# Reordering the middle stage between attention and experts: shared-expert products set between routing steps and slot-table batches, two buffers for the normalized rows

## The chip, the cores and the metric

The kernel runs on one core of a Trainium2 chip. The metric is device microseconds of one execution. Engines are TensorE (PE in the profile), VectorE (DVE), ScalarE (ACT), GpSimd (POOL) and SyncE (SP), which only issues DMAs. Each runs its own list of instructions in the order written; semaphores alone tie the lists together, so that a waiting instruction holds everything behind it on its engine.

## The reference

One transformer layer on 2 x 1024 tokens of width 512, all in float32: an adaptive layer norm, linear attention with 16 heads, a residual; then a second adaptive layer norm, a router, and a mixture of 32 experts (4 per token) with one shared expert that takes every token.

```python
h = _layernorm(x) * (1 + ca) + sa
x = x + ga * attention(h)
h = _layernorm(x) * (1 + cb) + sb            # "h2" in the kernel
scores = jnp.sqrt(jax.nn.softplus(h @ router_w.T))
_, idx = jax.lax.top_k(scores + expert_bias, 4)
probs = chosen scores, divided by their sum
out = sum over e of probs[:, e] * swiglu(h, gate_w[e], up_w[e], down_w[e])
out = out + swiglu(h, shared_gate_w, shared_up_w, shared_down_w)
x = x + gb * out
# swiglu(h, wg, wu, wd) = (silu(clip(h @ wg.T)) * clip(h @ wu.T)) @ wd.T, clip at -7 and 7
```

## The kernel before, in words

The 2048 tokens are 16 tiles of 128 rows (NT), in four groups of four tiles (NG, GT). The kernel has five stages.

1. Attention: normalization, projections, and the two small state matrices, group by group.
2. The attention output, tile by tile (TensorE's loop at line 884, VectorE's at 1270). Behind it comes, group by group, the second normalization: VectorE's `row_stats` (1244) and `row_norm` (1256), ScalarE's `std` (538), and GpSimd's `h2_row` (439) with the scale and shift. For the last two tiles VectorE does this itself (1319 to 1324). The rows stand in the buffer `xn`, which holds one group. SyncE stores each group to DRAM (345 to 352). `row_norm` for the next group waits until the group ahead has been transposed and its store has landed (1262 to 1264).
3. The middle stage, around which the change lies. For each group the router runs `router_logits` (864): parts 0 and 1 transpose the group's rows, which ScalarE copies out (`h_transposed`, 603), part 2 is the logits' product (line 873), which ScalarE copies to the one buffer `lgT` (613), and part 3 transposes them back (879). ScalarE's `score_parts` (615: absolute value, exponential, logarithm) and VectorE's `softplus` (1215) give the scores, ScalarE's `score` (626) takes the square root, VectorE's `choose` (1230) takes the best experts, GpSimd's `select` (446) sums the choices. The shared expert runs `shared_in` (910): four products of 3.5 us, two halves each of gate and up; VectorE's `shared_clip` (1330), ScalarE's `shared_silu` (657), VectorE's `shared_gate` (1342); `shared_out` (915), eight matmul steps, whose rows ScalarE or VectorE copies out (`shared_rows`, 663 and 1351) and SyncE stores (376 to 381). A copy of row t waits for the store of row t - 2. When all groups are selected, TensorE's `prefix` (925) counts slots, VectorE's `probs` (1359) and `places` (1369) turn them into places, and `slot_table` (VectorE 1393, TensorE 942) builds the table of tokens per slot in eight batches with two buffers; `tile_tables` (1418) says which expert each tile has.
4. The expert loop: about 80 tiles of 128 slots. GpSimd gathers the rows, TensorE multiplies with the tile's expert in two parts (high and low) of float32, GpSimd scatters the sums. Expert weights come in a ring of four places in `w_big`; experts 0 and 1 are loaded at 185 us, experts 2 and 3 from SyncE's lines 347 to 350.
5. The two sums are added, gated and stored.

The order of stage 3 is written out by hand: each engine walks the same list `ORDER` (257) and does its own part of each entry. Ahead of the list stand, outside it, group 2's logits (TensorE 907), the end of group 1's and all of group 2's scoring (ScalarE 649 to 655, VectorE 1325 to 1328), and group 3's normalization (VectorE 1316 to 1324).

```python
ORDER = [("in", 0), ("logits", NG - 1), ("out", 0), ("in", 1), ("prefix", 0), ("out", 1), ("in", 2), ("out", 2),
         ("table", 0), ("in", 3), ("first", 0), ("out", 3)]
```

Here "in" g and "out" g are the input and output products of the shared expert for group g, and "first" is what the first expert tile needs: the first gather, its transposes, and the first weight splits.

Of the kernel before, what the change touches and what calls it, by code (L numbers as in the profile page):

```python
# [21 lines left out]
P = 128  # L22
# [3 lines left out]
GT = 4  # L26
# [28 lines left out]
def layer(nc, x, wq, wk, wv, wo, router, bias, gate, up, down, sgate, sup, sdown, c, wmod, out):  # L55
    with ExitStack() as ctx:
# [92 lines left out]
        xn = work[:, 2 * C * GC:3 * C * GC].rearrange("p (t n) -> p t n", t=GT)  # L149
        te = scratch[:, 0:2 * D].rearrange("p (b n) -> p b n", b=2)  # L150
# [68 lines left out]
        h2_ready, h2_stored = sem("h2_ready"), sem("h2_stored")  # L219
# [33 lines left out]
        for g in range(NG):  # L253
            for m in range(2 * IC):
                number["SG", g, m] = len(number)

        ORDER = [("in", 0), ("logits", NG - 1), ("out", 0), ("in", 1), ("prefix", 0), ("out", 1), ("in", 2), ("out", 2),
                 ("table", 0), ("in", 3), ("first", 0), ("out", 3)]
# [22 lines left out]
        H2_AT = {GT * g + 7 + n: (GT * g + 2 * n, GT * g + 2 * n + 1) for g in range(NG - 1) for n in range(2)}  # L281

# [4 lines left out]
        def _(sp):  # L287
# [57 lines left out]
            for g in range(NG):  # L345
                if g == NG - 1:
                    sp.wait_ge(prod_done, number["wo", NT - 1] + 1)
                    for e in range(RING // 2, RING):
                        load_in(e, e)
                        load_down(e, e)  # L350
                sp.wait_ge(h2_ready, GT * (g + 1))
                sp.dma_start(h2_v[:, GT * g:GT * (g + 1), :], xn).then_inc(h2_stored, 16)
# [20 lines left out]
            for s in range(RING):  # L373
                note_arrival(0, s)
            acc_v = [a[0:TOK, :].rearrange("(t p) d -> p t d", p=P) for a in acc_dram]
            for t in range(NT):
                if t == GT:
                    sp.wait_ge(probs_ready, 1)
                    sp.dma_start(h2_dram[:, D:WX].rearrange("(t p) e -> p t e", p=P), rt[:, 5]).then_inc(probs_stored, 16)
                sp.wait_ge(sy_read, t + 1)  # L380
                sp.dma_start(acc_v[0][:, t, :], srow[:, t % 2, :]).then_inc(sums_begun[t % 2], 16)
            sp.wait_ge(tables_ready, 1)
# [19 lines left out]
        def _(pool):  # L402
# [36 lines left out]
            def h2_row(t):  # L439

                j = t % GT
                pool.wait_ge(xn_ready, NT + t + 1)
                link(pool.tensor_tensor(xn[:, j, :], xn[:, j, :], modrow[:, t // (T // P), ROWS.index(CB), :], ALU.mult))
                pool.tensor_tensor(xn[:, j, :], xn[:, j, :], modrow[:, t // (T // P), ROWS.index(SB), :], ALU.add).then_inc(h2_ready, 1)
# [37 lines left out]

            for kind, g in ORDER:
                if kind == "logits":
                    for n in range(NG // 2 - 1, NG):
                        select(n)
                if kind == "first":

                    pool.wait_ge(probs_stored, 16)
                    for u in range(2):  # L490
                        fetch(u, None, u)
# [42 lines left out]
        def _(sc):  # L534
# [115 lines left out]
            for n in range(2):  # L650
                h_transposed(NG // 2, n)
            score(NG // 2 - 1)
            h_transposed(NG // 2, 2)
            score_parts(NG // 2)
            score(NG // 2)

            def shared_silu(g):
                for m in range(IC):
                    n = IC * g + m
                    sc.wait_ge(clip_ready, n + 1)  # L660
                    sc.activation(te[:, n % 2, :], te[:, n % 2, :], ACT.Silu).then_inc(silu_ready, 1)
# [19 lines left out]

            for kind, g in ORDER:
                if kind == "in":
                    shared_silu(g)
                if kind == "logits":
                    for n in range(3):
                        h_transposed(g, n)
                    score_parts(g)
                    score(g)
                if kind == "first":  # L690
                    x_high(0, 0, first=True)

                    sc.wait_ge(route_over, 1)
                    sc.wait_ge(probs_stored, 16)
                    sc.wait_ge(prod_done, number["SG", NG - 1, 2 * IC - 1] + 1)
                    for e in range(AHEAD):
                        sc.wait_ge(arrived, 2 * e + 2)
                        for at, n in SPLIT:
                            split_hi(e, e * EW, at, n)
                if kind == "out" and g < NG - 1:  # L700
                    shared_rows(g)

# [64 lines left out]
        def _(pe):  # L767
# [96 lines left out]
            def router_logits(g, n):  # L864

                if n < 2:
                    pe.wait_ge(h2_ready, GT * (g + 1))
                    for m in (2 * n, 2 * n + 1):
                        transposes(tnum["h", g, m], [xn[:, j, m * P:(m + 1) * P] for j in range(GT)])
# [37 lines left out]
            for n in range(4):  # L907
                router_logits(NG // 2, n)

            def shared_in(g):  # L910
                for m in range(2 * IC):
# [30 lines left out]
            def slot_table():  # L942

                for b in range(BATCHES):
                    pe.wait_ge(batch_ready, b + 1)
# [17 lines left out]
            for kind, g in ORDER:  # L963
                if kind == "in":
                    shared_in(g)
                if kind == "logits":
                    for n in range(4):
                        router_logits(g, n)
                if kind == "out":
                    shared_out(g)  # L970
                if kind == "prefix":
                    prefix()
                if kind == "table":
                    tiles_experts()
                    slot_table()
                if kind == "first":
                    pe.wait_ge(slots_ready, 1)
                    transpose_x(0, 0, 0, 0, first=True)
                    pe.wait_ge(tables_ready, 1)
                    pairs = pe.value_load(tend_i[0:1, NE:NE + 1], min_val=TOK * K // P // 2 - 2, max_val=MAXT // 2 - 2) + 2  # L980
                    quads = pe.value_load(tend_i[0:1, NE + 1:NE + 2], min_val=TOK * K // P // 4 - 1, max_val=MAXT // 4 - 1) + 1
                    now = expert_of(0)

# [96 lines left out]
        def _(ve):  # L1080
# [236 lines left out]
            for t in range(NT - GT, NT):  # L1317
                row_norm(t)
            for t in range(OWN_H2, NT):

                b, j = t // (T // P), t % GT
                ve.wait_ge(xn_ready, NT + t + 1)
                link(ve.tensor_tensor(xn[:, j, :], xn[:, j, :], modrow[:, b, ROWS.index(CB), :], ALU.mult))
# [268 lines left out]
```

## Time and profile before

| what | value |
|---|---|
| runs shown | 882.67, 885.17, 885.79 us, median 885.17 |
| the profiled execution, its own time | 880.95 us |
| its span, first to last instruction | 879.2 us |
| busy share of the span: PE, DVE, ACT, POOL | 87%, 63%, 43%, 37% |
| mean granted clock of TensorE | 0.953 of full speed (2.4 GHz); the lower level, 1.2 GHz, is 0.50 |
| chain that ended last, by engine | PE 58%, DMA 14%, DVE 13%, POOL 4%, ACT 3% |

Times in the rows are counted from the span's start. In a timeline each row has its start, its length, the engine, the line of the kernel, the operation, what is written and read, and in brackets how long the engine sat idle ahead of it and what released it; rows of one kind that follow one another are merged (x16), and a float32 matmul counts as two instructions. In a row of windows the busy time of each engine comes with its count of instructions.

### The profile page before, as it was taken

The numbers are of one execution on the slowest core, as the hardware profiler recorded it, in microseconds if no ns is written. First come the engines' busy times: TensorE is split into PE (matmuls) and PEld (weight loads), VectorE is DVE, ScalarE is ACT, GpSimd is POOL, SyncE is SP. The second block draws the span as 40 slices with busy tenths as digits, with TensorE's granted clock in tenths as the row PEclk, the third lists the DMA queues.
The fourth block names the chain that finished last, engine by engine and source line by source line (L and its number), as shares of the span: only waits on it lengthen the run. The fifth ranks groups of instructions, "written<-read, shape, count | busy, mean of one in ns | idle before, by whom it ended". The sixth has DMA issues, their size and how long they took to land.

```text
span 879.2 us, 14884 instructions
## 1 busy us (share of the span) xinstructions
PE 760.9 (87%) x3592; PEld 576.8 (66%) x3594; DVE 556.9 (63%) x1156; ACT 380.6 (43%) x641; POOL 325.5 (37%) x235
## 2 busy tenths in 40 slices
PE   3799999989896689988899998999999999999800
PEld 1587888878764234355587876778888877877600
DVE  3755454257777833675866776767676776756448
ACT  3432232222243332110555765766675766655400
POOL 1000000003765300001176665567666666666400
PEclk9899999999999699999999998999999999999955
DMA  9707300050110501211279899788997989876588
GB/s 344 281 1 256 103 1 1 1 214 2 49 49 33 219 1 48 60 48 38 74 172 231 233 271 296 195 219 230 236 257 183 266 232 249 240 194 113 98 268 327
DMA packets 55199, 139.19 MB, mean 158 GB/s; under 512 B 7553, under 2 KB 7681, under 8 KB 54657
## 3 DMA queue, kind: packets, MB, share of 16 engines
q1 hardware_dynamic: 37088, 94.99, 30.3%
q0 software_dynamic: 18080, 43.82, 24.5%
q8 instruction: 16, 0.26, 0.1%
q14 instruction: 15, 0.11, 0.0%
HBM read 100.00 MB, written 38.80 MB: 158 GB/s over the span
## 4 chain that ended last, share of the span: by engine, by line
PE 58%; DMA 14%; DVE 13%; issue 6%; POOL 4%; ACT 3%; DVEq 1%; ACTq 0%; SPq 0%; POOLq 0%
DMA expert_sums<-scratch,stage_out 8%; PE ps L793 7%; PE ps L778 6%; PE ps L780 6%; PE ps L779 6%; PE ps L1003 5%; PE ps L1005 4%; PE ps L1006 4%; DMA work<-h_rows,stage_in 4%; PE ps L921 3%; PE ps L956 2%; PE ps L1047 2%; PE ps L1043 2%; PE ps L1044 2%; PE ps L805 2%
## 5 line engine op out<-in xcount | busy, mean ns | idle before, releaser
L500 POOL DMA_INDIRECT expert_sums<-scratch,stage_out x80 | 179.2, 2239 | 120.8 <-DVE stage_in L1445 56.0
L1005 PE MATMUL ps<-hi_ring,xgT_hi 128*128 x320 | 133.3, 417 | 4.2 <-DVE w_big L1456 4.2
L479 POOL DMA_INDIRECT work<-h_rows,stage_in x82 | 84.5, 1030 | 119.3 <-DVE stage_in L1415 72.2
L1006 PE MATMUL ps<-w_big,xgT_hi 128*128 x320 | 126.1, 394 | 0.0
L1456 DVE TENSOR_TENSOR w_big<-w_big,hi_ring (+1 forms) x64 | 111.6, 1748 | 0.0
L679 ACT ACTIVATE hi_ring<-w_big (+1 forms) x64 | 94.4, 1484 | 0.0
L437 POOL TENSOR_TENSOR xs<-xs,scratch 128x512 f32<-128x512 f32 x12 | 15.7, 1314 | 198.6 <-DVEq L1304 198.6
L1003 PE MATMUL ps<-hi_ring,xgT_lo 128*128 x320 | 87.1, 394 | 0.0
L1499 DVE TENSOR_TENSOR scratch<-scratch 128x256 f32<-128x256 f32 x80 | 34.1, 427 | 71.6 <-ACT scratch L724 70.1
L1495 DVE TENSOR_SCALAR scratch<-ps 128x512 f32<-128x512 f32 x80 | 55.2, 690 | 36.6 <-PE ps L1003 35.1
L1005 PEld LDWEIGHTS ps<-hi_ring,xgT_hi 128*128 128x128 f32 x320 | 60.8, 190 | 14.7 <-issue 5.4
L1003 PEld LDWEIGHTS ps<-hi_ring,xgT_lo 128*128 128x128 f32 x320 | 60.5, 189 | 14.3
L1006 PEld LDWEIGHTS ps<-w_big,xgT_hi 128*128 128x128 f32 x320 | 61.0, 191 | 9.6 <-issue 0.2
L1043 PE MATMUL ps<-hi_ring,actT_hi 128*128 x160 | 62.8, 393 | 0.8 <-ACT actT_hi L713 0.8
L1044 PE MATMUL ps<-w_big,actT_hi 128*128 x160 | 62.5, 390 | 0.0
L793 PE MATMUL ps<-w_qh 128*128 128x512 f32 x128 | 58.1, 614 | 0.0
L1142 DVE TENSOR_SCALAR scratch<-scratch 128x512 f32<-128x512 f32 x32 | 13.6, 426 | 69.3 <-ACT scratch L569 69.2
L1449 DVE TENSOR_TENSOR xgT_lo<-ps,xgT_hi 128x512 fp32r<-128x512 f32 x81 | 55.4, 683 | 0.0
L713 ACT ACTIVATE actT_hi<-ps 128x256 fp32r<-128x256 f32 x80 | 30.7, 384 | 56.3 <-PE ps L1030 55.5
L675 ACT ACTIVATE xgT_hi<-ps 128x512 fp32r<-128x512 f32 x81 | 48.6, 600 | 12.6 <-PE ps L956 9.8
L720 ACT ACTIVATE scratch<-ps,pcol 128x512 f32<-128x512 f32 x80 | 53.8, 672 | 0.0
L724 ACT ACTIVATE scratch<-scratch 128x256 f32<-128x256 f32 x80 | 33.4, 417 | 46.2 <-DVE scratch L1495 42.3
(222 smaller groups left out, 1508.1 us busy)
## 6 DMA issues: line engine op xcount, KB each, us to landing
w_big<-in_gate_dram SPq DMA_DIRECT2D x32, 512.0 KB, 4.4
w_big<-in_up_dram SPq DMA_DIRECT2D x32, 512.0 KB, 6.4
w_big<-in_down_dram SPq DMA_DIRECT2D x32, 512.0 KB, 5.6
expert_sums<-scratch SPq DMA_DIRECT2D x1, 4352.0 KB, 16.9
xs<-in_x_dram SPq DMA_DIRECT2D x4, 1024.0 KB, 10.3
h_rows<-work SPq DMA_DIRECT2D x4, 1024.0 KB, 4.2
expert_sums<-scratch SPq DMA_DIRECT2D x16, 256.0 KB, 2.0
w_qh<-expert_sums SPq DMA_DIRECT2D x8, 512.0 KB, 10.4
```

The source lines that it names most:

```text
L479: pool.indirect_dma_start(out=xg[:, slot, :], out_offset=None, in_=h2_dram, in_offset=bass.IndirectOffsetOnAxis(ap=stage_in[:, slot:slot + ...
L500: pool.indirect_dma_start(out=acc_dram[par], out_offset=bass.IndirectOffsetOnAxis(ap=stage_out[:, par:par + 1], axis=0), in_=ye[:, par, :] ...
L679: sc.activation(hi_ring[:, bass.ds(base + at, n)], w_big[:, bass.ds(base + at, n)], ACT.Copy)\
L793: mm = pe.matmul(out, *operands, start=first, stop=last)
L1003: mm = pe.matmul(ps[:, 2 + par, :], xgT_lo[:, par, cols], w_hi[:, :, kc, :], start=False, stop=(kc == C - 1))
L1005: pe.matmul(ps[:, 2 + par, :], xgT_hi[:, par, cols], w_hi[:, :, kc, :], start=(kc == 0), stop=False)
L1006: mm = pe.matmul(ps[:, 2 + par, :], xgT_hi[:, par, cols], w_lo[:, :, kc, :], start=False, stop=False)
L1043: pe.matmul(y, hi, d_hi[:, m, :], start=(m == 0), stop=False)
L1044: pe.matmul(y, hi, d_lo[:, m, :], start=False, stop=False)
L1449: ve.tensor_tensor(xgT_lo[:, par, :], ps[:, par, :], xgT_hi[:, par, :].bitcast(F32), ALU.subtract).then_inc(xgT_ready, 1)
L1456: ve.tensor_tensor(w.bitcast(F32R), w, hi_ring[:, bass.ds(base + at, n)].bitcast(F32), ALU.subtract).then_inc(w_ready, 1)
L1495: ve.tensor_scalar(guc[:, par, :], ps[:, 2 + par, :], -ALPHA, ALPHA, ALU.max, ALU.min).then_inc(guc_ready, 1)
```

## The change

The list `ORDER` goes. Each engine gets its part of stage 3 written out, in another order. TensorE does group 0's input products first, then group 2's and group 3's transposes and logits in turn, then group 0's output products, and runs the first two of group 3's four input products ahead of batches 3 and 6 of the slot table. ScalarE and VectorE follow with their parts; VectorE clips group 0's first half ahead of group 3's normalization, and group 3's first half ahead of the table's last batch. Rows of groups 1 and 3 get a buffer of their own, `xn_odd`, in the place of `w_big` that also holds expert 2's weights; so the loads of experts 2 and 3 come once group 3 has been transposed and all rows are stored, and SyncE notes their arrival only behind the stores of the shared rows. The diff without its context; where whole passages of the old order are only taken out, they are left out here:

```diff
@@ -147,6 +147,8 @@
+xn_odd = w_big[:, SB * PART:(SB + 1) * PART].rearrange("p (t n) -> p t n", t=GT)
+h2 = (xn, xn_odd)
@@ -216,7 +218,8 @@
-h2_ready, h2_stored = sem("h2_ready"), sem("h2_stored")
+h2_ready, h2_stored = sem("h2_ready"), [sem(f"h2_stored{n}") for n in range(2)]
+h2_own = sem("h2_own")
@@ -254,8 +257,9 @@
-ORDER = [("in", 0), ("logits", NG - 1), ("out", 0), ("in", 1), ("prefix", 0), ("out", 1), ("in", 2), ("out", 2),
-         ("table", 0), ("in", 3), ("first", 0), ("out", 3)]
+HALF = NG // 2
+IN_AT = (3, 6)
+LAST = NG - 1
@@ -279,6 +283,11 @@
+def wait_rows(eng, g):
+    eng.wait_ge(h2_ready, min(GT * (g + 1), OWN_H2))
+    if g == LAST:
+        eng.wait_ge(h2_own, NT - OWN_H2)
@@ -343,13 +352,14 @@
-        if g == NG - 1:
-            sp.wait_ge(prod_done, number["wo", NT - 1] + 1)
-            for e in range(RING // 2, RING):
-                load_in(e, e)
-                load_down(e, e)
-        sp.wait_ge(h2_ready, GT * (g + 1))
-        sp.dma_start(h2_v[:, GT * g:GT * (g + 1), :], xn).then_inc(h2_stored, 16)
+        wait_rows(sp, g)
+        sp.dma_start(h2_v[:, GT * g:GT * (g + 1), :], h2[g % 2]).then_inc(h2_stored[g % 2], 16)
+    sp.wait_ge(tr_done, tnum["h", LAST, C - 1] + 1)
+    for n in range(2):
+        sp.wait_ge(h2_stored[n], 8 * NG)
+    for e in range(RING // 2, RING):
+        load_in(e, e)
+        load_down(e, e)
@@ -370,7 +380,7 @@
-    for s in range(RING):
+    for s in range(RING // 2):
@@ -379,6 +389,8 @@
+    for s in range(RING // 2, RING):
+        note_arrival(0, s)
@@ -438,10 +450,10 @@
-        j = t % GT
+        row = h2[t // GT % 2][:, t % GT, :]
-        link(pool.tensor_tensor(xn[:, j, :], xn[:, j, :], modrow[:, t // (T // P), ROWS.index(CB), :], ALU.mult))
-        pool.tensor_tensor(xn[:, j, :], xn[:, j, :], modrow[:, t // (T // P), ROWS.index(SB), :], ALU.add).then_inc(h2_ready, 1)
+        link(pool.tensor_tensor(row, row, modrow[:, t // (T // P), ROWS.index(CB), :], ALU.mult))
+        pool.tensor_tensor(row, row, modrow[:, t // (T // P), ROWS.index(SB), :], ALU.add).then_inc(h2_ready, 1)
@@ -480,15 +492,11 @@
...
+    for g in range(HALF - 1, NG):
+        select(g)
+    pool.wait_ge(probs_stored, 16)
+    for u in range(2):
+        fetch(u, None, u)
@@ -647,18 +655,10 @@
...
+    def shared_silu(g, m):
+        n = IC * g + m
+        sc.wait_ge(clip_ready, n + 1)
+        sc.activation(te[:, n % 2, :], te[:, n % 2, :], ACT.Silu).then_inc(silu_ready, 1)
@@ -679,27 +679,37 @@
...
+    shared_silu(0, 0)
+    for n in range(2):
+        h_transposed(HALF, n)
+    shared_silu(0, 1)
+    score(HALF - 1)
+    h_transposed(HALF, 2)
+    for n in range(2):
+        h_transposed(LAST, n)
+    score_parts(HALF)
+    score(HALF)
+    h_transposed(LAST, 2)
+    shared_rows(0)
+    score_parts(LAST)
+    shared_silu(1, 0)
+    score(LAST)
+    shared_silu(1, 1)
+    shared_rows(1)
+    for m in range(IC):
+        shared_silu(2, m)
+    shared_rows(2)
+    shared_silu(LAST, 0)
+    shared_silu(LAST, 1)
+    x_high(0, 0, first=True)
+    sc.wait_ge(route_over, 1)
+    sc.wait_ge(probs_stored, 16)
+    sc.wait_ge(prod_done, number["SG", LAST, 2 * IC - 1] + 1)
+    for e in range(AHEAD):
+        sc.wait_ge(arrived, 2 * e + 2)
+        for at, n in SPLIT:
+            split_hi(e, e * EW, at, n)
@@ -864,9 +874,9 @@
-            pe.wait_ge(h2_ready, GT * (g + 1))
+            wait_rows(pe, g)
-                transposes(tnum["h", g, m], [xn[:, j, m * P:(m + 1) * P] for j in range(GT)])
+                transposes(tnum["h", g, m], [h2[g % 2][:, j, m * P:(m + 1) * P] for j in range(GT)])
@@ -904,11 +914,8 @@
-    for n in range(4):
-        router_logits(NG // 2, n)
-    def shared_in(g):
-        for m in range(2 * IC):
+    def shared_in(g, parts_=range(2 * IC)):
+        for m in parts_:
@@ -942,6 +949,8 @@
+            if b in IN_AT:
+                shared_in(LAST, (IN_AT.index(b),))
@@ -960,27 +969,30 @@
...
+    shared_in(0)
+    for n in range(3):
+        router_logits(HALF, n)
+    for n in range(2):
+        router_logits(LAST, n)
+    router_logits(HALF, 3)
+    router_logits(LAST, 2)
+    shared_out(0)
+    router_logits(LAST, 3)
+    shared_in(1)
+    prefix()
+    shared_out(1)
+    shared_in(2)
+    shared_out(2)
+    tiles_experts()
+    slot_table()
+    shared_in(LAST, range(len(IN_AT), 2 * IC))
+    pe.wait_ge(slots_ready, 1)
+    transpose_x(0, 0, 0, 0, first=True)
+    pe.wait_ge(tables_ready, 1)
+    pairs = pe.value_load(tend_i[0:1, NE:NE + 1], min_val=TOK * K // P // 2 - 2, max_val=MAXT // 2 - 2) + 2
+    quads = pe.value_load(tend_i[0:1, NE + 1:NE + 2], min_val=TOK * K // P // 4 - 1, max_val=MAXT // 4 - 1) + 1
+    now = expert_of(0)
+    shared_out(LAST)
@@ -1259,10 +1271,10 @@
-            if g:
-                ve.wait_ge(tr_done, tnum["h", g - 1, C - 1] + 1)
-                ve.wait_ge(h2_stored, 16 * g)
-        ve.tensor_scalar(xn[:, j, :], xs[:, t, :], meanvar[:, j, 0:1], rstd[:, j:j + 1], ALU.subtract, ALU.mult)\
+            if g >= 2:
+                ve.wait_ge(tr_done, tnum["h", g - 2, C - 1] + 1)
+                ve.wait_ge(h2_stored[g % 2], 16 * (g // 2))
+        ve.tensor_scalar(h2[g % 2][:, j, :], xs[:, t, :], meanvar[:, j, 0:1], rstd[:, j:j + 1], ALU.subtract, ALU.mult)\
@@ -1314,19 +1326,6 @@
...
@@ -1392,8 +1391,11 @@
-        ve.wait_ge(h2_stored, 16 * NG)
+        for n in range(2):
+            ve.wait_ge(h2_stored[n], 8 * NG)
+            if b == BATCHES - 1:
+                shared_clip(LAST, 0)
@@ -1455,33 +1457,43 @@
...
+    shared_clip(0, 0)
+    for t in range(NT - GT, NT):
+        row_norm(t)
+    for t in range(OWN_H2, NT):
+        row = h2[LAST % 2][:, t % GT, :]
+        ve.wait_ge(xn_ready, NT + t + 1)
+        link(ve.tensor_tensor(row, row, modrow[:, B - 1, ROWS.index(CB), :], ALU.mult))
+        ve.tensor_tensor(row, row, modrow[:, B - 1, ROWS.index(SB), :], ALU.add).then_inc(h2_own, 1)
+    shared_clip(0, 1)
+    softplus(HALF - 1)
+    shared_gate(0)
+    choose(HALF - 1)
+    softplus(HALF)
+    choose(HALF)
+    shared_clip(1, 0)
+    softplus(LAST)
+    choose(LAST)
+    shared_clip(1, 1)
+    shared_gate(1)
+    probs()
+    places()
+    shared_clip(2, 0)
+    shared_clip(2, 1)
+    shared_gate(2)
+    slot_table()
+    tile_tables()
+    shared_clip(LAST, 1)
+    shared_gate(LAST)
+    ve.wait_ge(tables_ready, 1)
+    take_p(0, 0, expert_of(0))
+    x_low(0, 0)
+    for n in range(len(SPLIT)):
+        split_lo(0, 0, n)
+    shared_rows(LAST)
+    for e in range(1, AHEAD):
+        for n in range(len(SPLIT)):
+            split_lo(e, e * EW, n)
```

## Rows read from the trace of the kernel before

**Rows 1.** Windows: stretch, its us, engines' busy us, granted clock, DMA share, GB/s

```profile
283.00:288.00 5.00, 4.31 (x17) 3.23 (x18) 0.18 (x1) 2.58 (x5) 1.21 (x3) 0.50 0.83 248
...
288.00:300.00 12.00, 5.29 (x8) 0.99 (x6) 11.09 (x16) 0.64 (x2) 5.81 (x4) 0.64 0.80 319
...
600.00:834.00 234.00, 227.86 (x1129) 185.72 (x1128) 158.97 (x319) 146.58 (x268) 151.59 (x94) 1.00 0.83 210
```

**Rows 2.** Timeline of TensorE from 300 us: start, us, instructions, idle before and its releaser

```profile
300.76 16.36 PE L793 MATMUL ps<-w_qh 128*128 128x512 f32 x32
...
316.96 1.04 PE L773 MATMUL ps<-ident,work 128*128 128x128 f32 x8
...
320.34 3.62 PE L873 MATMUL ps<-w_qh,rw 128*32 128x512 f32 x8 [0.75 <-ACT w_qh L610]
...
330.88 3.70 PE L921 MATMUL ps<-w_qh,work 128*128 128x512 f32 x8 [2.18 <-ACT scratch L668]
...
373.25 8.83 PE L921 MATMUL ps<-w_qh,work 128*128 128x512 f32 x16 [1.98 <-DVE work L1349]
...
402.63 2.03 PE L947 MATMUL ps<-work,w_qh 128*128 128x102 f32 x16 [1.06 <-DVE w_qh L1404]
...
404.50 13.92 PE L793 MATMUL ps<-w_qh 128*128 128x512 f32 x32
...
428.25 0.79 PE L1005 MATMUL ps<-hi_ring,xgT_hi 128*128 x1
```

**Rows 3.** Timeline of TensorE ahead of that

```profile
277.51 0.43 PE L879 MATMUL ps<-ident,work 32*128 32x32 f32 x4
...
282.99 3.83 PE L773 MATMUL ps<-ident,work 128*128 128x128 f32 x16 [5.06 <-POOL work L444]
...
287.51 5.78 PE L873 MATMUL ps<-w_qh,rw 128*32 128x512 f32 x8 [0.69 <-ACT w_qh L610]
...
300.20 0.63 PE L879 MATMUL ps<-ident,work 32*128 32x32 f32 x4 [6.91 <-ACT work L613]
```

**Rows 4.** Timeline of VectorE

```profile
280.62 0.38 DVE L1253 BATCH_NORM_AGGREGATE meanvar<-stats 128x2 f32<-128x6 f32 x4
...
288.29 3.81 DVE L1265 TENSOR_SCALAR work<-xs,meanvar,rstd 128x512 f32<-128x512 f32 x4 [4.88 <-DMA h_rows<-work]
...
296.07 0.69 DVE L1324 TENSOR_TENSOR work<-work,modrow 128x512 f32<-128x512 f32 x1
...
302.79 0.23 DVE L1220 TENSOR_SCALAR w_qh<-w_qh 128x128 f32<-128x128 f32 x1 [0.37 <-ACT w_qh L622]
...
308.77 0.69 DVE L1336 TENSOR_SCALAR scratch<-ps 128x512 f32<-128x512 f32 x1
...
350.16 0.69 DVE L1362 TENSOR_TENSOR w_qh<-work,w_qh 128x512 f32<-128x512 bf16 x1
...
361.57 0.23 DVE L1391 CAST slot_f<-top 128x128 f32<-128x128 int32 x1
...
399.41 2.03 DVE L1401 TENSOR_SCALAR work<-iota_f,slot_f,work 128x102 f32<-128x102 f32 x8
...
401.36 1.22 DVE L1404 TENSOR_TENSOR w_qh<-iota_f,slot_f 128x1024 f32<-128x1024 f32 x1
```

**Rows 5.** Timeline of GpSimd

```profile
334.19 0.45 POOL L452 TENSOR_TENSOR work<-w_qh 128x128 bf16<-128x128 f32 x1
...
411.34 0.95 POOL L479 DMA_INDIRECT work<-h_rows,stage_in  x1 [2.04 <-DMA work<-h_rows,stage_in]
```

**Rows 6.** DMA issues from 180 to 440 us: count, KB each, median us to landing

```profile
expert_sums<-scratch SPq DMA_DIRECT2D x16, 256.0 KB, 2.0
...
w_big<-in_down_dram SPq DMA_DIRECT2D x4, 512.0 KB, 8.1
```

**Rows 7.** Timeline of ScalarE

```profile
325.40 1.28 ACT L622 ACT_TABLE_LOAD   x1
...
326.69 0.31 ACT L622 ACTIVATE w_qh<-w_qh 128x128 f32<-128x128 f32 x1
```

More of the change, by code:

```diff
@@ L481, in fetch @@
                     .then_inc(gathered[slot % 2], 16)
[L483 to L491, printed above, removed]
+            for g in range(HALF - 1, NG):
[3 more added lines that the diff above has]
+                fetch(u, None, u)
             pool.wait_ge(tables_ready, 1)
@@ L649, in _ @@
             std(2 * NG - 1)
[L650 to L661, printed above, removed]
+            def shared_silu(g, m):
+                n = IC * g + m
+                sc.wait_ge(clip_ready, n + 1)
+                sc.activation(te[:, n % 2, :], te[:, n % 2, :], ACT.Silu).then_inc(silu_ready, 1)
             def shared_rows(g):
@@ L680, in split_hi @@
                     .then_inc(hi_ready, 1)
[L682 to L701, printed above, removed]
+            shared_silu(0, 0)
[28 more added lines that the diff above has]
+                    split_hi(e, e * EW, at, n)
             sc.wait_ge(tables_ready, 1)
@@ L962, in _ @@
             pe.wait_ge(shared_loaded, 48)
[L963 to L982, printed above, removed]
+            shared_in(0)
[22 more added lines that the diff above has]
+            shared_out(LAST)
             pe.wait_ge(prod_read, number["SG", NG - 1, 2 * IC - 1] + 1)
@@ L1316, in _ @@
             row_stats(NT - 1)
[L1317 to L1323, printed above, removed]
-                ve.tensor_tensor(xn[:, j, :], xn[:, j, :], modrow[:, b, ROWS.index(SB), :], ALU.add).then_inc(h2_ready, 1)
-            softplus(NG // 2 - 1)
-            choose(NG // 2 - 1)
-            softplus(NG // 2)
-            choose(NG // 2)
             def shared_clip(g, m):
@@ L1456, in split_lo @@
                 ve.tensor_tensor(w.bitcast(F32R), w, hi_ring[:, bass.ds(base + at, n)].bitcast(F32), ALU.subtract).then_inc(w_ready, 1)
-            for kind, g in ORDER:
-                if kind == "in":
-                    if g == NG - 1:
-                        tile_tables()
-                    shared_clip(g, 0)
-                    shared_clip(g, 1)
-                    shared_gate(g)
-                if kind == "logits":
-                    softplus(g)
-                    choose(g)
-                if kind == "prefix":
-                    probs()
-                    places()
-                if kind == "table":
-                    slot_table()
-                if kind == "first":
-                    ve.wait_ge(tables_ready, 1)
-                    take_p(0, 0, expert_of(0))
-                    x_low(0, 0)
-                    for n in range(len(SPLIT)):
-                        split_lo(0, 0, n)
-                if kind == "out" and g == NG - 1:
-                    shared_rows(g)
-                    for e in range(1, AHEAD):
-                        for n in range(len(SPLIT)):
-                            split_lo(e, e * EW, n)
+            shared_clip(0, 0)
```

## The prediction

> **What bounds the kernel now.** I read the run by stretches first, then TensorE's timeline, then those of the engines that release it. The span is 879.2 us, and from 428 us on the expert loop takes nearly half of it with TensorE at its full level and 97% busy [rows 1]; the change doesn't touch that loop, so what counts is when its first product starts, 428.25 us [rows 2]. Ahead of it lies the middle stage, from the last attention product to there. In the stretches from 283 to 300 us the granted clock is 0.50 and 0.64: TensorE first waits, then works at the lower of its two levels [rows 1]. Its timeline says why: the last logits of group 1 leave it at 277.9, then it waits 5.06 us for group 2's rows, runs that group's transposes and logits slowly (3.83 and 5.78 us), and waits 6.91 us for ScalarE's copy of them [rows 3]. VectorE, which feeds both, is itself held: done with statistics at 281.0, it waits 4.88 us until the store of group 2's rows has emptied the one row buffer, and writes group 3's rows until 296.8 [rows 4]. Only then come the scores of group 1, and only behind those the copy. The first shared-expert product starts at 300.76 although its input, group 0, is long there, and with a cold start the four take 16.36 us where four others take 13.92 [rows 2]. That is the waste; smaller ones are waits of 2.18 and 1.98 us ahead of output products [rows 2] and a slot table where VectorE makes a batch in 3.1 us, while TensorE multiplies it in 2.03 [rows 2, 4].
>
> **The start of the input products.** In the new order nothing stands between group 1's logits and in(0), the four input products of group 0. Weights and operands are there and the banks are free as soon as the attention output is read. So in(0) starts at 277.9 instead of 300.76. TensorE has been busy until then, so I give it the full-level 13.9 us [rows 2], 3.5 a product: end 291.8 instead of about 317. If it ran as slowly as the old first one (16.36), 2.5 us would go; better than full is excluded. I take full, since the lower level stands in rows behind a wait and here there is none.
>
> **Groups 2 and 3.** A group's transposes and logits take 7.0 us at full level (316.96 to the end of the logits at 323.96) [rows 2]. Group 2's, formerly in the gap, now cost TensorE those 7.0 on the path: 298.8. Group 3's follow: 305.8. VectorE must keep up. Its new first step, the clip of in(0)'s first half, holds it until the second product is done at 284.9 and read (0.69 us), 285.6; the rows of group 3 wait behind it, a new wait. What they waited for is gone: their buffer has not been used since group 1. They took 8.5 us (288.29 to 296.76) with GpSimd at work beside them [rows 4], and I keep that: 294.1. Two clips make it 295.5, and the first half of a 6.0 us selection (scores' logarithm to chosen experts, 302.79 to 308.77) [rows 4] 298.2, so that ScalarE's square root ends by 298.8, just as the logits of group 2 are done. Two paths tie here; whatever is late on VectorE's side passes on one to one. TensorE then has out(0), 16 matmuls or two times 3.70 less their overlap, 7.2 us: 313.0, without the old wait of 2.18, since ScalarE reads the rows as they come. With 0.4 for group 3's last transposes in(1) starts at 313.4, where it was 334.5 (330.88 plus 3.70) [rows 2]: 21.1 us gained so far.
>
> **A new wait at the prefix.** in(1) ends at 327.3. VectorE's clip of its first half stands ahead of group 3's selection, and keeps VectorE until the second product is read, 321.1. Add the selection's 6.0: 327.1; add GpSimd's three sums of 0.45 each with their gaps, 1.5 [rows 4, 5]: 328.6. The prefix product, which had no wait, now waits 1.3 us: 19.8 left. The second half's clips and the gate lie behind this selection and end at 329.8, which is ahead of the shifted start of the probabilities (350.16 less 19.8 is 330.4) [rows 4]. From there to the slot table nothing changes: the 11.6 us of probabilities and places (350.16 to 361.80) still run beside in(2), and the wait of 1.98 ahead of out(2) stays.
>
> **The table.** It began with TensorE's first batch at 382.02 (373.25 plus 8.83) [rows 2] and ended at 404.66, then in(3) took 13.9. Now in(3)'s first product goes ahead of batch 3 and its second ahead of batch 6. Each is 3.5 us against some 1.06 us that TensorE waits per batch, so VectorE is held: 1.4 us until batch 3 releases its buffer, 1.6 until the second product can be clipped, and the two clips are 1.4 more. The table grows by 4.4, in(3)'s rest shrinks by 6.9: 2.5 gained, 22.3 in all. Bounds: with the products wholly inside the waits only the clips count, 5.5 gained; with both wholly on the path, 7.0 and 1.4 against 6.9, 1.5 lost. I take the middle by the count of buffers.
>
> **The end.** Tables, first tile's transposes, out(3) and the weight splits keep their order. But the gather of the first tile was landed 6.7 us behind the last batch (404.66 to 411.34) [rows 2, 5] under 13.9 us of products; now the cover is 7.0. It just holds; a microsecond late costs one. I take nothing for it.
>
> **DMA queues.** SyncE's loads of experts 2 and 3 move from behind the last attention product to behind group 3's transposes, about 302 us, since expert 2's place is now the second row buffer. They are six transfers of 512 KB, 3.1 MB, some 10 us at the 248 to 319 GB/s of those stretches [rows 1]; they are needed over 100 us later. The stores of shared rows come behind them. Such a store lands in 2.0 us, a load of that stretch in 8.1 [rows 6]. ScalarE's third and fourth row copies wait for the first two stores, so they come at about 314 instead of 312. Group 3's logarithm behind them is done at 317.8, ahead of VectorE's 321.1: hidden. Noting experts 2 and 3 only behind all rows costs nothing, as they are first split after the first tile's products. The other stores of rows (h2) have TensorE and VectorE beside them as before.
>
> **Sum.** 22.3 us. The profiled execution took 880.95 us, 1.75 outside its span; it becomes 858.6. The median of the runs is 885.17, 4.2 above that execution, so the median becomes 862.9.
>
> **Rivals.** (a) Group 3's selection comes later. ScalarE has two more function switches than before in this order, and does the row copies ahead of that group's logarithm. If the first two row stores take the 8.1 us of a load, the last copy ends at 318.5, the logarithm at 322.1 and the square root 1.8 us later than counted; with a full 10 us of loads ahead it is 4.2. The prefix waits as long: 865 to 867. For it speaks that all these go through one queue, against it that the loads are mostly through when the stores come. A longer switch would do the same. In the trace a switch is 1.28 us, and the function starts 0.01 us behind it (325.40, 326.69) [rows 7]. The Trainium skill (ScalarE: Activation LUTs, "What ACT_TABLE_LOAD costs") puts the same load at about 1283 ns but adds a drain of about 1380 ns; with that drain on each of the four switches from group 3's exponential to its square root the gain would be an estimated 19.8 us. The rows show no such drain. (b) The table and the gather at their bad ends: 1.5 lost instead of 2.5 gained there, a microsecond or two for the gather: 867 to 869. (c) The expert loop does not move as a block: it waits here and there for weights and gathers, and those waits may fall otherwise; 5 to 10 us would give 868 to 873. Against it: it starts from the same preloaded experts and tables. (d) Slower: the clock. The new order feeds in(1) and in(2), 27.8 us of work at full level, behind short waits (1.3 at the prefix, 1.98 ahead of out(2)); if TensorE ran these products and some more at the lower level, each us of work would cost another. From 22.3 us of such work on the gain is gone, from 26.7 the kernel is slower by over 0.5%, at 890 us. For it: 0.50 and 0.64 [rows 1]; against it: those follow waits of 5 to 7 us. (e) It doesn't do what it says, in(0) being held by something the rows don't show: then the order loses what in(0) gained, within 0.5% of 885.
>
> **Numbers.** Forecast 0.63, its own range 859 to 866; (a) 0.13, (b) 0.10, (c) 0.08, (d) 0.03, (e) 0.03. The low end is set by the table's good bound and no wait at the prefix, 22.3 + 3.0 + 1.3 or about 858, the high end by (b) and half of (c): 858 to 870. About 0.5%, 4.4 us, is what a measurement can tell from no change: faster 0.94, same 0.03, slower 0.03.
>
> **What would show it.** First shared product right behind 277.9 and clock near 1.00 from 278 to 300; no DMA wait ahead of group 3's normalization; in(1) near 313; a wait of about 1 us ahead of the prefix; the table some 27 us long; the first expert product near 406; a loop as long as before. A wait above 3 us ahead of the prefix or the first transposes, or a loop longer by 5, would make it wrong.

## The result, and the profile after

The changed kernel takes 862.40 us (median of 4 runs, 860.76 to 863.87); beside it the kernel before took 885.48 (4 runs, 882.67 to 888.11). The ratio is 0.974, with a 95% interval of 0.9695 to 0.9784: faster by 23.1 us, where 22.3 were forecast. The profiled execution took 863.22 us with a span of 861.4. That single pair of profiles differs by only 17.7 us, and the two spans by 17.8; what is known of the rest stands below.

The windows of the changed kernel (columns as in rows 1), the first three around the start of the middle stage, the last in the expert loop:

```profile
278.00:283.00 5.00, 5.00 (x20) 3.03 (x19) 4.74 (x8) 2.38 (x4) 3.12 (x3) 1.00 0.00 0
283.00:288.00 5.00, 5.00 (x13) 2.22 (x12) 1.63 (x7) 4.67 (x6) 3.75 (x5) 1.00 0.31 117
288.00:300.00 12.00, 10.91 (x38) 4.99 (x37) 11.56 (x16) 4.30 (x6) 5.83 (x4) 1.00 0.28 105
582.00:816.00 234.00, 228.52 (x1132) 186.22 (x1131) 159.36 (x320) 147.10 (x269) 151.45 (x94) 1.00 0.84 209
```

TensorE's granted clock is 1.00 all through 278 to 300 us, where it was 0.50 from 283 to 288 and 0.64 from 288 to 300 before [rows 1], and up to 288 us the engine is busy without a gap; the loop looks the same. TensorE's timeline of the changed kernel:

```profile
280.11 0.43 PE L889 MATMUL ps<-ident,work 32*128 32x32 f32 x4
280.46 14.00 PE L803 MATMUL ps<-w_qh 128*128 128x512 f32 x32
...
308.23 7.13 PE L928 MATMUL ps<-w_qh,work 128*128 128x512 f32 x16
...
315.65 14.00 PE L803 MATMUL ps<-w_qh 128*128 128x512 f32 x32
330.78 0.39 PE L936 MATMUL ps<-work,before 128*128 128x512 bf16 x1 [1.13 <-POOL work L464]
...
355.88 7.13 PE L928 MATMUL ps<-w_qh,work 128*128 128x512 f32 x16 [1.98 <-DVE work L1348]
...
362.96 3.71 PE L956 MATMUL ps<-work,w_qh 128*128 128x102 f32 x32
...
388.02 2.73 PE L956 MATMUL ps<-work,w_qh 128*128 128x102 f32 x16 [2.10 <-DVE w_qh L1406]
390.54 8.06 PE L803 MATMUL ps<-w_qh 128*128 128x512 f32 x16
398.44 0.60 PE L965 MATMUL ps<-ident,work 128*128 128x128 f32 x4
...
408.44 0.80 PE L1017 MATMUL ps<-hi_ring,xgT_hi 128*128 x1
```

I call the middle stage what lies from group 1's last transposes (line 889, formerly 879) to the first expert product. It took 150.74 us (277.51 to 428.25) [rows 2, 3] and takes 128.33 (280.11 to 408.44): 22.4 gained. in(0), 16.36 us long before [rows 2], takes 14.00 here and comes right behind the transposes, and the waits of 5.06 and 6.91 [rows 3] are gone. Two rows of the kernel before, its table's first batches and the transposes that follow in(3), mark the end of its middle stage:

```profile
382.02 3.71 PE L947 MATMUL ps<-work,w_qh 128*128 128x102 f32 x32
...
418.26 0.60 PE L956 MATMUL ps<-ident,work 128*128 128x128 f32 x4
```

From the stage's start to the table the gain is 21.66 us (104.51 to 82.85), from there to the end of in(3) 0.76 (36.24 to 35.48), and behind that nothing (9.99 to 10.00). VectorE of the changed kernel:

```profile
288.45 3.81 DVE L1277 TENSOR_SCALAR w_big<-xs,meanvar,rstd 128x512 f32<-128x512 f32 x4
...
322.82 0.69 DVE L1339 TENSOR_SCALAR scratch<-ps 128x512 f32<-128x512 f32 x1 [2.67 <-PE ps L803]
323.43 0.22 DVE L1232 TENSOR_SCALAR w_qh<-w_qh 128x128 f32<-128x128 f32 x1
...
375.45 2.04 DVE L1403 TENSOR_SCALAR work<-iota_f,slot_f,work 128x102 f32<-128x102 f32 x8 [1.18 <-PE ps L956]
...
381.63 0.68 DVE L1335 TENSOR_SCALAR scratch<-ps 128x512 f32<-128x512 f32 x1
384.20 0.69 DVE L1339 TENSOR_SCALAR scratch<-ps 128x512 f32<-128x512 f32 x1 [1.89 <-PE ps L803]
384.80 2.03 DVE L1403 TENSOR_SCALAR work<-iota_f,slot_f,work 128x102 f32<-128x102 f32 x8
```

Group 3's rows start without the store's wait of 4.88 [rows 4]. The rows from 375.45 on show the new cost of the table: VectorE waits 1.18 us for a batch's buffer, clips in(3)'s first product, waits 1.89 us for the second and clips that, and only then makes the last batch, for which TensorE waits 2.10 us.

### The profile page after: what moved, and what is told of

The parts are those of the page before. It is cut to its first block, busy times and chain, and to the rows that moved or that the text cites. A ratio compares the mean times of both kernels' runs of the same rounds, so it can differ in the third digit from the quotient of the medians.

```text
span 861.4 us, 14889 instructions
## 1 busy us (share of the span) xinstructions
PE 757.5 (88%) x3593; PEld 576.7 (67%) x3594; DVE 556.2 (65%) x1156; ACT 383.0 (44%) x643; POOL 324.3 (38%) x235
## 4 chain that ended last, share of the span: by engine, by line
PE 62%; DMA 13%; DVE 10%; issue 7%; POOL 4%; ACT 3%; DVEq 1%; ACTq 0%; SPq 0%; POOLq 0%
DMA expert_sums<-scratch,stage_out 6%; PE ps L788 6%; PE ps L790 6%; PE ps L789 6%; PE ps L803 6%; DMA work<-h_rows,stage_in 5%; PE ps L1015 5%; PE ps L1017 5%; PE ps L1018 5%; PE ps L928 3%; PE ps L965 3%; PE ps L1059 3%; PE ps L1055 2%; PE ps L1056 2%; PE ps L783 2%
## 5 line engine op out<-in xcount | busy, mean ns | idle before, releaser
L965 PE MATMUL ps<-ident,work 128*128 128x128 f32 x324 | 49.7, 276 | 5.3 <-DMA work<-h_rows,stage_in 5.1
```

The costliest lines, as they stand in the source:

```text
L965: mm = pe.transpose(ps[:, par, m * P:(m + 1) * P], xg[:, slot, m * P:(m + 1) * P], ident[:, :])
```

## The experiments

The kernel before took a median of 884.7 us beside e1 to e4 (13 runs) and 884.4 beside e5 to e8 (11 runs). Stages are counted as above. Besides the median, each has its stage's length, since single runs scatter by more than several of these edits are worth.

**e1: in(3) whole behind the table.**

```diff
-IN_AT = (3, 6)
+IN_AT = ()
...
-                    if b == BATCHES - 1:
-                        shared_clip(LAST, 0)
...
             tile_tables()
+            shared_clip(LAST, 0)
             shared_clip(LAST, 1)
```

> The changed kernel with in(3) whole behind the slot table and both clips behind the tables. The middle stage, from the last transposes of group 1 to the first expert product, took 150.74 us before and 128.33 us after the change. Theory by the forecast's sum: the interleaving is worth 2.5 us, so the stage is about 130.8 us. Rival, by the trace after the change, where the table grew by 5.0 us and the rest of in(3) ran at a clock of 0.82: it is worth only about 0.8, so about 129.1 us, with the table back at 22.6 us, in(3) at 13.9 and the clock at 1.00 in it. Second rival: the products fill waits wholly, 133.8 us.

862.89 us (860.92 to 868.26), ratio 0.9778 (0.9736 to 0.982). TensorE's timeline of e1:

```profile
353.50 8.83 PE L928 MATMUL ps<-w_qh,work 128*128 128x512 f32 x16 [1.99 <-DVE work L1348]
...
362.28 3.72 PE L956 MATMUL ps<-work,w_qh 128*128 128x102 f32 x32
...
384.75 13.92 PE L803 MATMUL ps<-w_qh 128*128 128x512 f32 x32
398.50 0.60 PE L965 MATMUL ps<-ident,work 128*128 128x128 f32 x4
```

Table and in(3) take 36.22 us, as in the kernel before (36.24), against 35.48 interleaved: the interleaving is worth 0.74, not 2.5, as the first rival said. The stage takes 130.77 us, which looks like the 130.8 of the theory; but out(2) took 8.83 us in this execution and 7.13 in the changed kernel's, and without these 1.70 it is 129.07, the rival's 129.1. The medians can't tell 0.5 us apart; the rows can, since the same stretch is compared with itself.

**e2: the new order with one row buffer.**

```diff
-        h2 = (xn, xn_odd)
+        h2 = (xn, xn)
...
-                    if g >= 2:
-                        ve.wait_ge(tr_done, tnum["h", g - 2, C - 1] + 1)
-                        ve.wait_ge(h2_stored[g % 2], 16 * (g // 2))
+                    if g:
+                        ve.wait_ge(tr_done, tnum["h", g - 1, C - 1] + 1)
+                        ve.wait_ge(h2_stored[(g - 1) % 2], 16 * ((g - 1) // 2 + 1))
```

> The changed kernel with one row buffer again, so that group 3's normalization waits for the transposes and the store of group 2. Theory: in the new order the transposes of group 2 come behind in(0), so the rows start some 8.5 to 9 us later (about 297 instead of 288.45 us), the scores of group 1 and with them the copy of group 2's logits come as much later, and the stage is 136 to 138 us. Rival: VectorE waits for in(0)'s second product anyway, so the second buffer saves next to nothing: 128 to 131 us. Total 870 to 872 by the theory, 862 to 865 by the rival.

872.12 us (871.57 to 874.73), ratio 0.9869 (0.9837 to 0.99); the stage takes 140.26. VectorE of e2, then TensorE of e2:

```profile
295.44 3.81 DVE L1277 TENSOR_SCALAR work<-xs,meanvar,rstd 128x512 f32<-128x512 f32 x4 [8.63 <-PE ps L783]
```

```profile
304.01 1.65 PE L783 MATMUL ps<-ident,work 128*128 128x128 f32 x8 [4.31 <-issue]
309.47 1.94 PE L783 MATMUL ps<-ident,work 128*128 128x128 f32 x8 [3.81 <-ACT w_qh L618]
...
312.09 4.84 PE L883 MATMUL ps<-w_qh,rw 128*32 128x512 f32 x8
```

VectorE waits 8.63 us for group 2's transposes, which now stand behind in(0), and has group 3's rows done at 303.91. TensorE waits 4.31 us until then, and after the first transposes 3.81 us for ScalarE, whose copy of them stands behind the square root of group 1's scores (at 308.06) and so behind VectorE's late scoring; its logits run partly at the lower level (granted clock 0.61 from 304 to 317; 4.84 where 3.62 is the full-level time [rows 2]). Without the second buffer 10.5 us are gained (150.74 to 140.26, out(2) taking 8.83 in both). The stage is longer than the 136 to 138 us expected; 1.70 of that is this out(2).

**e3: the second buffer with the old order.** The kernel before, with the buffers, waits and loads of the changed one and `ORDER` as it was:

```diff
+        xn_odd = w_big[:, SB * PART:(SB + 1) * PART].rearrange("p (t n) -> p t n", t=GT)
+        h2 = (xn, xn_odd)
...
-                    if g:
-                        ve.wait_ge(tr_done, tnum["h", g - 1, C - 1] + 1)
-                        ve.wait_ge(h2_stored, 16 * g)
-                ve.tensor_scalar(xn[:, j, :],
+                    if g >= 2:
+                        ve.wait_ge(tr_done, tnum["h", g - 2, C - 1] + 1)
+                        ve.wait_ge(h2_stored[g % 2], 16 * (g // 2))
+                ve.tensor_scalar(h2[g % 2][:, j, :],
...
```

> The kernel before with the second buffer alone, in the old order. Theory: VectorE's wait of 4.88 us for the store goes, the chain of rows, scores of group 1 and copy comes 4.9 us earlier, and the stage is 144 to 146 us, the rest of the gain being the order's. Rival 1: the gain needs the order, the buffer alone gives under 1 us: 150 us. Rival 2: the buffer is most of the gain: under 135 us.

879.54 us (10 runs, 872.75 to 882.13), ratio 0.9939 (0.9914 to 0.9964); the stage takes 147.39, 3.4 less than before. TensorE of e3:

```profile
283.41 3.84 PE L786 MATMUL ps<-ident,work 128*128 128x128 f32 x16 [5.08 <-POOL work L457]
...
296.04 0.50 PE L892 MATMUL ps<-ident,work 32*128 32x32 f32 x4 [2.06 <-ACT work L626]
296.46 8.71 PE L806 MATMUL ps<-w_qh 128*128 128x512 f32 x16
...
326.24 5.40 PE L934 MATMUL ps<-w_qh,work 128*128 128x512 f32 x8 [2.18 <-ACT scratch L681]
```

The wait for ScalarE's copy falls from 6.91 [rows 3] to 2.06, but the one for group 2's rows stays at 5.08, in(0) still starts slowly (8.71 us for its first half), and half of out(0) runs partly at the lower level (granted 0.72 from 326 to 332), 5.40 where 3.70 stood [rows 2]: part of the 4.9 is given back. These 1.70 us may belong to the execution, since the same half ran at the full level behind the same wait of 2.18 before [rows 2]; without them the stage would be 145.7, as expected. Buffer alone 3.4, order alone 10.5, both together 20.7 (e4, below; out(2) takes 8.83 in all four of these profiles): neither does the other's work, and 6.9 us come only from having both, or 5.2 if those 1.70 are the execution's. The medians agree: 5.2 and 12.6 us alone, 23.1 together, 5.3 more than the sum.

**e4: experts 2 and 3 loaded behind the stores of group 0's shared rows.**

```diff
-            for e in range(RING // 2, RING):
-                load_in(e, e)
-                load_down(e, e)
...
                 if t == GT:
+                    for e in range(RING // 2, RING):
+                        load_in(e, e)
+                        load_down(e, e)
                     sp.wait_ge(probs_ready, 1)
```

> The changed kernel with the loads of experts 2 and 3 issued behind the first four stores of shared rows instead of ahead of them. Theory: ScalarE's wait of 4.06 us for the first store shrinks to under 1 us, but group 3's logarithm was hidden by VectorE's clip, so the stage stays at 128 to 129 us. Rival (a) of the prediction, that the late copies delay group 3's selection: the wait of 1.13 us ahead of the prefix shrinks and the stage with it, to about 127 us.

860.99 us in one run; the stage takes 130.00. ScalarE's row copies in the changed kernel, and then in e4:

```profile
316.62 1.24 ACT L668 ACTIVATE scratch<-ps 128x512 f32<-128x512 f32 x2 [4.06 <-DMA expert_sums<-scratch]
...
318.05 1.28 ACT L630 ACT_TABLE_LOAD   x1
319.34 0.31 ACT L630 ACTIVATE w_qh<-w_qh 128x128 f32<-128x128 f32 x1
...
320.96 0.40 ACT L632 ACTIVATE w_qh<-w_qh,ones_col 128x128 f32<-128x128 f32 x1
```

```profile
310.97 0.60 ACT L668 ACTIVATE scratch<-ps 128x512 f32<-128x512 f32 x1 [1.12 <-PE ps L928]
```

TensorE's prefix, out(2), last batch and rest of in(3) in e4:

```profile
328.06 0.39 PE L936 MATMUL ps<-work,before 128*128 128x512 bf16 x1 [1.11 <-POOL work L464]
...
353.16 8.83 PE L928 MATMUL ps<-w_qh,work 128*128 128x512 f32 x16 [1.98 <-DVE work L1348]
...
387.00 3.26 PE L956 MATMUL ps<-work,w_qh 128*128 128x102 f32 x16 [2.10 <-DVE w_qh L1406]
390.05 7.51 PE L803 MATMUL ps<-w_qh 128*128 128x512 f32 x16
```

ScalarE's wait of 4.06 us for a store is gone, and the prefix waits 1.11 us as it did (1.13): the delay is real and hidden. In the changed kernel group 3's logarithm is done at 321.36, and VectorE takes it up at 323.43. The stage is 1.7 us longer than the changed kernel's, which is what out(2) took more (8.83 for 7.13).

**e5: the clip of in(3)'s first half behind the build of the last batch.**

```diff
-                    if b == BATCHES - 1:
-                        shared_clip(LAST, 0)
...
+                shared_clip(LAST, 0)
                 ve.wait_ge(batch_used, BATCHES)
```

> The changed kernel with VectorE's clip of in(3)'s first half behind the build of the last slot batch instead of ahead of it. In the runs so far the stretch from the table's first batch to the end of in(3) is 35.5 us with the products interleaved and 36.2 without, so they gain 0.7 where the forecast had 2.5. Theory: the two clips and the wait between them (3.2 us of VectorE) stand ahead of the last batch, TensorE waits 2.10 us for it and then works at the lower clock; moved behind it, the stretch is 31.5 to 32.5 us and the last batch and the rest of in(3) run at the full clock (2.0 and 7.0 us). Rival: the loss is the products' own time between the batches, then the stretch stays above 34.5.

856.92 us (856.51 to 857.14), ratio 0.9694 (0.9665 to 0.9722); the stage takes 124.32, table and in(3) 31.47. TensorE of e5:

```profile
362.93 3.71 PE L956 MATMUL ps<-work,w_qh 128*128 128x102 f32 x32
...
383.96 3.71 PE L956 MATMUL ps<-work,w_qh 128*128 128x102 f32 x32
387.51 7.05 PE L803 MATMUL ps<-w_qh 128*128 128x512 f32 x16
394.40 0.60 PE L965 MATMUL ps<-ident,work 128*128 128x128 f32 x4
```

The last two batches now run together (x32, 3.71 us) without the 2.10 wait, and in(3)'s rest at full level: 7.05 instead of 8.06. So the interleaving was spoilt by the place of that one clip: with it moved, running half of in(3) inside the table is worth 4.8 (36.24 to 31.47). Of the 4.0 us against the changed kernel (35.48), 1.7 are the lower clock (2.73 and 8.06 for 2.03 and 7.05); the other 2.3 are the delay itself.

**e6: group 3's selection ahead of the clips of in(1).** ScalarE's and TensorE's parts move with it, out(0) in two halves around the last transposes:

```diff
-            shared_out(0)
-            router_logits(LAST, 3)
+            shared_out(0, range(2))
+            router_logits(LAST, 3)
+            shared_out(0, range(2, GT))
...
-            shared_rows(0)
-            score_parts(LAST)
-            shared_silu(1, 0)
-            score(LAST)
+            shared_rows(0, range(2))
+            score_parts(LAST)
+            score(LAST)
+            shared_rows(0, range(2, GT))
+            shared_silu(1, 0)
...
-            shared_clip(1, 0)
             softplus(LAST)
             choose(LAST)
+            shared_clip(1, 0)
```

> The changed kernel with group 3's last transposes in the middle of out(0), its scores on ScalarE ahead of the last two row copies and its selection on VectorE ahead of the clips of group 1. Theory: the wait of 1.13 us ahead of the prefix is VectorE's order, so it goes (under 0.2) and in(1) to prefix is 13.8 us end to end; the stage is about 1.1 us shorter than its like. Rival: the selection now delays the clip of in(1)'s first half and TensorE waits inside in(1) for a bank, over 14.5 us, so nothing is gained.

858.86 us in one run; the stage takes 130.12. TensorE of e6:

```profile
314.21 13.90 PE L804 MATMUL ps<-w_qh 128*128 128x512 f32 x32
328.16 1.80 PE L939 MATMUL ps<-work,ones 128*128 128x480 bf16 x15
...
375.83 3.44 PE L957 MATMUL ps<-work,w_qh 128*128 128x102 f32 x16 [1.48 <-DVE w_qh L1408]
```

The prefix comes without a wait, and the table starts 81.55 us into the stage instead of 82.85 (this stage starts at 278.57): 1.3 gained, for 1.1 expected. But behind the same wait of 1.48 us ahead of batch 5 the clock falls (granted 0.66 from 375 to 380 us; 3.44 where the changed kernel took 2.03 at 1.00), table and in(3) take 38.57 us instead of 35.48, and the gain is gone in this profile. Inconclusive by the total, clear for the wait.

**e7: the gates by halves,** so that the first half's gate doesn't stand behind the second half's clip:

```diff
             shared_clip(2, 0)
+            shared_gate(2, (0,))
             shared_clip(2, 1)
-            shared_gate(2)
+            shared_gate(2, (1,))
...
+            shared_gate(LAST, (0,))
             shared_clip(LAST, 1)
-            shared_gate(LAST)
+            shared_gate(LAST, (1,))
```

> The changed kernel with the first half's gate of groups 2 and 3 ahead of the second half's clips. Theory: the waits ahead of out(2) and out(3), 1.98 and 1.55 us, shrink by one gate of 0.64 to about 1.35 and 0.9; if the lower clock in out(2), 8.83 us in most runs against 7.13 in one, comes of that wait, out(2) is 7.1 as well. Rival: the lower clock comes all the same, 8.8. Stage 1.3 us or 3.0 us below 130.0.

866.72 us in one run; the stage takes 127.90. TensorE of e7:

```profile
354.24 7.13 PE L928 MATMUL ps<-w_qh,work 128*128 128x512 f32 x16 [1.57 <-DVE work L1348]
...
403.64 3.70 PE L928 MATMUL ps<-w_qh,work 128*128 128x512 f32 x8 [1.43 <-DVE scratch L1356]
```

Ahead of out(2) the wait is 1.57 instead of 1.98, 0.41 less where 0.64 were expected. Whether the shorter wait keeps the clock up isn't decided: out(2) is at 7.13, but e6 has 7.13 behind the whole wait of 1.99. Ahead of out(3) 0.41 is saved at its first half (1.14 for 1.55) and 0.42 waited more at its second (1.43 for 1.01), as VectorE's copies come no sooner; nothing is won there. The total is high although the stage is short: the expert loop took 458.2 us, from the first expert product to the end of the span, against 453.0 in the changed kernel.

**e8: e5, e6 and e7 together.**

> The three edits together. Theory: the gains add, 3.5 plus 1.1 plus 1.3 or so, and the stage is 123 to 125 us where the changed kernel has 128.3 to 130.0; total 856 to 858 us. Rival: what is gained ahead of the table is lost again to the gather of the first tile, which lands some 6.7 us behind the last batch with 7.0 us of products ahead: then 126 to 128 us.

855.23 us (6 runs, 852.72 to 861.21), ratio 0.968 (0.9647 to 0.9714): faster than the kernel before, and not told apart from e5. Its median lies 7.2 us below the changed kernel's, but the single runs overlap and weren't taken side by side. The stage takes 122.62, 5.7 less than the changed kernel's: the gains add (4.0, 1.3 and 0.4). TensorE of e8:

```profile
351.91 7.13 PE L929 MATMUL ps<-w_qh,work 128*128 128x512 f32 x16 [1.57 <-DVE work L1350]
...
383.57 7.05 PE L804 MATMUL ps<-w_qh 128*128 128x512 f32 x16
```

The rival didn't come: the first tile's gather is through at 390.38, and in(3) ends at 390.47 with the transposes right behind it.

## Why the prediction held, and where it missed

**What bounds the kernel, and in(0).** Held. in(0) starts 0.35 us into the stage and takes 14.00 us. That the waste was the order and the one buffer together is shown by e2 and e3, which have one each.

**Groups 2 and 3.** Held. Group 3's rows took 8.5 us (288.45 to 296.94), as taken. The stage began 2.6 us later than before, so their end is 294.3 on the old times, for a forecast of 294.1. The two paths tie as written: ScalarE's square root starts at 301.08, and group 2's logits make way for the next transposes at 301.24. in(1) starts 35.54 us into the stage; forecast were 35.9. Against 56.9 before that is 21.4 gained, for 21.1.

**The prefix.** Held: 1.13 us for 1.3, released by GpSimd's last sum. Its cause is the clip ahead of the selection: VectorE waits 2.67 us for the second product (322.82), while the logarithm is done at 321.36. e6 puts the selection first, with ScalarE's and TensorE's parts of it, and the wait goes.

**The table.** This is the step that failed: "The table grows by 4.4, in(3)'s rest shrinks by 6.9: 2.5 gained". From its start to in(3) the table went from 22.48 us (382.02 to 404.50 [rows 2]) to 27.58, 5.1 more; in(3)'s rest from 13.76 to 7.90, 5.9 less: 0.76 gained. The count of buffers gave VectorE's delay rightly: 1.18 us for batch 3's buffer, 1.89 until the second product can be clipped and 1.28 for the two clips make 4.35, where 1.4, 1.6 and 1.4 were counted. What the forecast put at nothing, without a reason, is the clock behind that delay. TensorE waits 2.10 us for the last batch, and what follows runs partly at the lower of its two levels (granted 0.64 from 388 to 392 us): the last batch takes 2.73 us and not 2.03, the half of in(3) 8.06 and not 7.05. These 1.7 us are the whole miss, 2.5 against 0.76. And they aren't this execution's alone: of the five profiles with this wait of 2.10 (the changed kernel, e2, e4, e6, e7), four have 10.77 to 10.81 us for the two rows together and e6 has 12.25, where the full level makes 9.08. e5 takes the clip from there and gains 4.0 (35.48 to 31.47); the interleaving is then worth 4.8, near my good bound of 5.5.

**What made up for it.** out(2) took 8.83 us in the profile before [rows 2] and 7.13 in this one, both behind a wait of 1.98. I had kept it as it was. That 1.7 belongs to the execution and not to the change: of the eight profiles with this wait of 1.98 or 1.99 us, five have 8.83 (the kernel before, e1 to e4) and three 7.13 (the changed kernel, e5, e6). Without it the stage's gain is 20.7, and e4, whose out(2) is slow again, shows that very number (150.74 to 130.00). So the forecast of 22.3 for the stage was some 1.6 us too high, about the table's miss.

**The sum against the medians.** The pair of profiles differs by 17.8 in span: 22.4 less in the stage, 2.6 more ahead of it, 2.0 more behind it. Of the 2.6, 1.8 fall near 195 us, in a stretch that the change doesn't touch: from 195 to 199 us the granted clock of the changed kernel is 0.62, where the kernel before, 1 us earlier, has 1.00. In the eight experiments the stage begins anywhere from 277.40 to 280.08 us, so this is scatter. That the median came within 0.5 us of the forecast is therefore partly luck: the execution of before that I summed against lay 3.5 to 4.5 below its medians, the one of after 0.8 above its own. Where the other executions of the kernel before spend that time isn't shown, as only this one was profiled; of the 23.1 us between the medians some 20.7 are shown in the stage, and the rest stays open.

**The end and the queues.** Held. The first tile's gather ended 6.6 us behind the last batch (GpSimd's third gather begins at 397.39, where batch 7 ends at 390.75), and in(3) ended at 398.44, so it cost nothing. The row stores did come late, ScalarE's third copy at 316.62, or 314.0 on the old times, just as counted.

**The rivals.** (a) fell: its delay exists and is hidden, as e4 shows. A drain at ScalarE's function switches isn't there either: the exponential starts 0.01 us behind the load (318.05, 1.28 and 319.34 above), and from its end at 319.65 to the logarithm at 320.96 there are 1.31 us, of which the next load takes 1.28. The Trainium skill (ScalarE: Activation LUTs, "What ACT_TABLE_LOAD costs") adds a drain of about 1380 ns to such a load; these rows differ, and they decide. (b) is true in part of its number and not in its cause: the table gained 0.76 and not 2.5, but by the clock and not by the products' own time between the batches, as e5 shows, and the gather cost nothing. (c) exists as scatter, not as a loss: the rest of the span behind the first expert product took 450.95 us before and 453.0 after, and 448.3 to 458.2 in the experiments, none of which touches that loop. TensorE's waits for gathered rows, by line, in the changed kernel, in e7 and in e6:

```profile
L965 PE MATMUL ps<-ident,work 128*128 128x128 f32 x324 | 49.7, 276 | 5.3 <-DMA work<-h_rows,stage_in 5.1
```

```profile
L965 PE MATMUL ps<-ident,work 128*128 128x128 f32 x324 | 50.0, 278 | 8.6 <-DMA work<-h_rows,stage_in 8.6
```

```profile
L966 PE MATMUL ps<-ident,work 128*128 128x128 f32 x324 | 49.6, 276 | 2.6 <-DMA work<-h_rows,stage_in 2.5
```

The longest loop (e7) goes with 8.6 us of them and the shortest (e6) with 2.5, and e7 has stretches of 10 us in which the granted clock is 0.83 (686 to 696 and 746 to 756 us). What decides which execution gets them stays open. e8, with the same edit of the gates, has a loop of 458.0 us and 8.9 us of these waits in its profile, so that the edit as a cause isn't excluded; but four of e8's six runs are 3.7 to 7.6 us shorter than the profiled one. (d) came in small, and at a place that it did not name, the last batch of the table: 1.7 us. in(1) and in(2) ran at the full level in every profile of the new order (13.90 to 14.00 us). (e) did not come.

## What to carry to other kernels

An engine that is to start early needs both a place in the order and a buffer that is free: here each alone gave a part (10.5 and 3.4 us), and both together more than their sum. When long work is slipped between the steps of a ring of buffers, look at where the in-order partner waits for it: a consumer placed ahead of the last step passed its delay on and let the clock fall as well, and one step later it cost nothing (e5). And compare stage by stage from row to row, since totals of single executions of one kernel differed by 4 us and more (880.95 to 888.11 for the kernel before).

## What the runs showed of the hardware that I had not expected

The same wait gives either clock: 1.98 or 1.99 us ahead of out(2) was followed by 7.13 us of work in the changed kernel and in e6, and by 8.83 in the kernel before and in e1; 1.48 us ahead of the table's batch 5 by 2.03 or by 3.44 (e6). And where the clock fell behind one of these waits, it cost nearly the same: 1.70 us at out(2), 1.70 at the half of out(0) in e3 (5.40 for 3.70), 1.69 to 1.73 behind the 2.10 us ahead of the last batch in four of five profiles. A single profile of such a stage so carries 1.7 us, or in e6 3.1, that another one doesn't.
